# The first and the last steps of an attention stage get piece lists of their own, and late row products move from GpSimd to VectorE

**Trace summary.** How to read it: one execution, slowest core, us unless ns; L and a number is a source line. 1 busy time by engine, 2 the same in 40 slices (tenths; PEclk the granted TensorE clock), 3 DMA queues, 4 the chain that set the end, 5 groups by cost and what they waited for, 6 DMA issues and landing times. The chain is left out here.

```text
span 1039.4 us, 26947 instructions
## 1 busy us (share of the span) xinstructions
PE 896.1 (86%) x7486; PEld 718.9 (69%) x7519; DVE 829.0 (80%) x2292; ACT 728.0 (70%) x1795; POOL 589.3 (57%) x781
## 2 busy tenths in 40 slices
PE   2368999999999999999999989840999999999474
PEld 1256777776776776777777766520999999999421
DVE  2458898899899899899999887766677777777278
ACT  4766888897887888878886654630676767677356
POOL 8000345446676666667668676883466666666400
PEclk9568999999999999999999999965999999999898
DMA  1035464444435545545344455052333333332196
GB/s 56 11 95 141 95 150 94 120 104 128 125 100 137 132 115 125 128 123 131 100 123 128 126 140 139 23 136 91 97 91 100 88 97 96 92 91 74 50 254 189
DMA packets 138080, 115.22 MB, mean 111 GB/s; under 512 B 18400, under 2 KB 126564, under 8 KB 137968
## 3 DMA queue, kind: packets, MB, share of 16 engines
q1 hardware_dynamic: 120880, 92.76, 35.2%
q0 software_dynamic: 8640, 16.93, 5.1%
q10 hardware_dynamic: 8448, 4.20, 1.4%
HBM read 61.12 MB, written 52.58 MB: 109 GB/s over the span
## 5 line engine op out<-in xcount | busy, mean ns | idle before, releaser
L577 POOL TENSOR_SCALAR_AFFINE_SELECT b_PT<-b_PT 128x256 f32<-128x256 f32 (+1 forms) x384 | 193.0, 519 | 188.3 <-ACT b_PT L763 184.9
L1074 DVE TENSOR_REDUCE b_m_neg<-b_ps_m 128x2 f32<-128x512 f32 (+1 forms) x384 | 256.0, 679 | 41.5 <-PE b_ps_m L1476 22.4
L763 ACT ACTIVATE b_PT<-b_ps_s 128x512 f32<-128x512 f32 x384 | 223.9, 598 | 54.1 <-PE b_ps_s L1452 27.1
L1798 POOL DMA_INDIRECT results<-e_Y,e_X x142 | 161.3, 1136 | 101.7 <-issue 55.2
L1826 ACT ACTIVATE e_h<-e_ps,e_w 128x256 f32<-128x256 f32 x284 | 111.6, 474 | 73.6 <-PE e_ps L1899 72.5
L612 POOL DMA_INDIRECT slots<-c_pay,b_pos x128 | 128.6, 1004 | 41.1 <-issue 29.1
L1906 PE MATMUL e_ps_y<-e_w,e_h 128*128 128x128 f32 x1136 | 139.8, 277 | 0.0
L1906 PEld LDWEIGHTS e_ps_y<-e_w,e_h 128*128 128x128 f32 x1136 | 133.8, 194 | 0.0
L1476 PE MATMUL b_ps_m<-c_QK 128*128 128x256 f32 x512 | 120.6, 324 | 0.0
L1455 PE MATMUL b_ps_s<-c_QK 128*128 128x512 f32 x256 | 116.9, 467 | 1.3 <-ACT b_PT L763 1.3
L1469 PE MATMUL b_ps_m<-c_QK 128*128 128x128 f32 x512 | 97.0, 313 | 3.5 <-DMA c_QK<-qk_scr 3.5
(11 more groups left out here) (217 smaller groups left out, 2166.2 us busy)
## 6 DMA issues: line engine op xcount, KB each, us to landing
c_QK<-qk_scr SPq DMA_DIRECT2D x128, 192.0 KB
qk_scr<-b_qk_hi SPq DMA_DIRECT2D x64, 256.0 KB, 2.7
e_X<-slots SPq DMA_DIRECT2D x71, 130.0 KB, 2.3
qk_scr<-b_qk_lo SPq DMA_DIRECT2D x32, 256.0 KB, 3.0
f_G<-results SPq DMA_DIRECT2D x32, 256.0 KB, 3.5
a_X<-in_L_attn_x_dram SPq DMA_DIRECT2D x16, 256.0 KB, 6.5
x<-a_X SPq DMA_DIRECT2D x16, 256.0 KB
b_X<-x SPq DMA_DIRECT2D x32, 128.0 KB, 5.7
```

The source lines that it names most:

```text
L577: nc.gpsimd.affine_select(out=tri, in_=tri, compare_op=ALU.is_ge, fill=0.0, base=0, pattern=[[0, tri.shape[1]], [1, P]], channel_multiplie ...
L763: nc.scalar.activation(PT[:, g % 2, q % 3], ps_s[:, q % 2], ACT.Exp, scale=HD ** -0.5).then_inc(s_e, 1)
L1074: nc.vector.tensor_reduce(out, scores, AX.X, ALU.max, negate=True).then_inc(s_red, 1)
L1798: nc.gpsimd.indirect_dma_start(dram["results"][:, :], bass.IndirectOffsetOnAxis(X[:, j.of(NB_X), u, D:D + 1].bitcast(u32), 0), Y[:, n, u, ...
```

**Old kernel.**

| what | value |
|---|---|
| median of 3 runs | 1040.4 us |
| the profiled execution, its span | 1041.1 us, 1039.4 us |
| TensorE busy | 896.1 us (86%) |
| VectorE busy | 829.0 us (80%) |
| ScalarE busy | 728.0 us (70%) |
| GpSimd busy | 589.3 us (57%) |
| mean granted TensorE clock | 0.941 |
| last scatter issued, first expert matmul | 713.24 us, 726.20 us |

**Reference program.**

```python
x = x + cell(_layernorm(x), W, b, input_bias, scale)      # gates i, f, o, z; a scan over the rows; RMS norm
# then, on _layernorm(x):
q, k, v = split(xn @ w_qkv)
scores = q k^T / sqrt(8), causal;  attn = softmax(scores)
h = layernorm(xn + (attn @ v) @ w_o, g1, b1)
probs = softmax(h @ wg); topv, topi = top_k(probs, 2); topv /= topv.sum(-1)
h1 = gelu(h @ w1[e] + bb1[e]);  y = h1 @ w2[e] + bb2[e]     # for the two experts of each row
x = x + layernorm(h + moe, g2, b2)
```

**Modification.**

- `layers`: the steps up to 3 and from 32 on no longer run the odd and even lists. Each engine has a function `first` and a function `last`, a flat list of the same pieces in an order of its own. Steps 4 to 31 keep an odd and an even list, with their pieces in another order (the diff of those is left out below but for GpSimd's).
- For sequences 29, 30 and 31 the two products of `rows` run on VectorE (`late_rows`); GpSimd keeps the copy of the targets for them.
- ScalarE's casts of `w1` into the high halves (8, formerly in a row) and VectorE's low halves (8, formerly behind `tables`) are pieces of the last lists. VectorE's `tables` stands last.
- The eight paddings are issued by two queues, SyncE's and ScalarE's, four each, once GpSimd has issued its last scatter (`s_sends`); before, SyncE issued all eight as soon as their places were known.
- The waits for the scatters and the paddings to land stand at the head of the expert stage, on SyncE, and no longer at the end of `layers` on GpSimd and SyncE.
- ScalarE preloads an activation table at its start; the wait of TensorE for VectorE's preparation is moved behind its first transpositions, and `cell.diag` is made later.

```diff
+LATE = 29
...
-        s_sent = [sem(f"b_sent{k}") for k in range(RING)]
+        s_sent, s_pad = kept["s_sent"], kept["s_pad"]
+        s_sends = sem("b_sends")
...
@@ -519,11 +521,11 @@
             sync.wait_ge(s_base, 1)
-            for e in range(E):
-                row = sync.value_load(base_i[0:1, e:e + 1], min_val=0, max_val=E * REGION * TILE)
+            ends = [sync.value_load(base_i[0:1, e:e + 1], min_val=0, max_val=E * REGION * TILE) for e in range(E // 2)]
+            sync.wait_ge(s_sends, 1)
+            for row in ends:
                 sync.dma_start(dram["slots"][bass.ds(row, TILE), :].rearrange("(p u) d -> p u d", u=SUB), pads[:, :, :]).then_inc(s_pad, 16)
             sync.wait_ge(s_brow, 16 * (3 * E + 2))
-            sync.wait_ge(s_pad, 16 * (E + 1))
...
+            def clear():
+
+                ids = sorted(k.num for k in of_cell)
+                assert ids == list(range(ids[0], ids[-1] + 1))
+                pool.sem_clear(range(ids[0], ids[-1] + 1))
...
@@ -581,6 +589,10 @@
                 if not d.exists(B):
                     return
                 r = d.of(RING)
+                if d.base >= LATE:
+                    need(pool, s_sent[r], d.turn(RING) * 64)
+                    targets(LAST.index(d.base))
+                    return
                 need(pool, s_h0, d + 1)
                 need(pool, s_h, d)
...
@@ -619,37 +631,94 @@
                     sends(s, 0)
                     sends(s, 1)
                     mask(c, 0)
+                    rows(d)
+                    mask(c, 1)
                     sends(s, 2)
-                    mask(c, 1)
-                    rows(d)
                     mask(c, 2)
                     sends(s, 3)
                     mask(c, 3)
                 else:
                     sends(s, 0)
                     mask(c, 0)
+                    mask(c, 1)
+                    sends(s, 1)
                     cell_divisor(gi)
-                    sends(s, 1)
-                    mask(c, 1)
                     mask(c, 2)
                     sends(s, 2)
                     mask(c, 3)
+                    sends(s, 3)
                     rows(d)
-                    sends(s, 3)
-
-            for s in range(GROUND, STEPS_B):
+
+            def first():
+
+                tables()
+                cell_divisor(Count(0))
+                cell_divisor(Count(1))
+                cell_divisor(Count(2))
+
...
+            def last():
+
+                mask(Count(28), 0)
+                sends(Count(32), 0)
+                mask(Count(28), 1)
+                mask(Count(28), 2)
+                sends(Count(32), 1)
...
+                sends(Count(37), 1)
+                sends(Count(37), 2)
+                sends(Count(37), 3)
+                sends(Count(38), 0)
+                sends(Count(38), 1)
+                sends(Count(38), 2)
+                sends(Count(38), 3)
+                sends(Count(39), 0)
+                sends(Count(39), 1)
+                sends(Count(39), 2)
+                sends(Count(39), 3)
+                sends(Count(40), 0)
+                sends(Count(40), 1)
+                sends(Count(40), 2)
+                sends(Count(40), 3)
+
+            first()
+            for s in range(4, 32):
                 step(Count(s))
-                if s == -3:
-                    tables()
-                if s == B + 3:
-                    ids = sorted(k.num for k in of_cell)
-                    assert ids == list(range(ids[0], ids[-1] + 1))
-                    pool.sem_clear(range(ids[0], ids[-1] + 1))
-            for r in range(RING):
-                pool.wait_ge(s_sent[r], 64 * len(range(r, B, RING)))
+            last()
+            nc.gpsimd.memset(sent_mark[:, :], 0.0).then_inc(s_sends, 1)
 
         @block.scalar
...
+            act.preload_act_table_set("natural_log_exp_and_others")
             act.wait_ge(c_load, 64)
             act.wait_ge(c_prep, 4)
...
@@ -752,6 +821,12 @@
                 need(act, c_x1, g)
                 nc.scalar.activation(cell.r_rms[:, :], cell.ln_ss[:, :], ACT.Exp, scale=-0.5).then_inc(c_rms, 1)
 
+            def high(e):
+
+                act.wait_ge(s_w1, 16 * E)
+                act.wait_ge(s_s, 12 * B)
+                nc.scalar.copy(kept["w1"][:, e, 0, :], kept["w1_f"][:, e, :]).then_inc(s_w1hi, 1)
...
@@ -864,71 +939,235 @@
+            def first():
+
+                cell_root(Count(0))
+                cell_rows(Count(0))
+                weights()
+                cell_high(Count(0))
+                cell_root(Count(1))
...
+            def last():
+
+                exp(Count(28), 0)
+                exp(Count(28), 1)
+                exp(Count(28), 2)
+                exp(Count(28), 3)
+                evac_o(Count(27))
...
+                exp(Count(31), 9)
+                exp(Count(31), 10)
+                logits(Count(28))
+                exp(Count(31), 11)
+                attended(Count(30))
...
+                attended(Count(31))
+                high(4)
+                logits(Count(29))
+                high(5)
+                route_ranks(9)
+                high(6)
+                hidden(Count(30))
+                logits(Count(30))
+                route_ranks(10)
+                route_gap(10)
+                root_out(Count(31))
+                hidden(Count(31))
+                route_gap(11)
+                logits(Count(31))
+                route_ranks(11)
+                high(7)
+                route_ranks(12)
+                route_gap(12)
+
...
+            first()
+            for s in range(4, 32):
                 step(Count(s))
-                if s == -3:
-                    weights()
-                if s == B + 4:
-                    act.wait_ge(s_w1, 16 * E)
-                    act.wait_ge(s_s, 12 * B)
-                    for e in range(E):
-                        nc.scalar.copy(kept["w1"][:, e, 0, :], kept["w1_f"][:, e, :]).then_inc(s_w1hi, 1)
+            last()
+
+            act.wait_ge(s_base, 1)
+            ends = [act.value_load(base_i[0:1, e:e + 1], min_val=0, max_val=E * REGION * TILE) for e in range(E // 2, E)]
+            act.wait_ge(s_sends, 1)
+            for row in ends:
+                act.dma_start(dram["slots"][bass.ds(row, TILE), :].rearrange("(p u) d -> p u d", u=SUB), pads[:, :, :]).then_inc(s_pad, 16)
 
...
@@ -941,11 +1180,11 @@
             dve.wait_ge(c_prep, 2)
             nc.vector.tensor_scalar(cell.bias_i[:, :], cell.bias_i[:, :], 1.0 / CAP, None, ALU.mult).then_inc(c_prep, 1)
             nc.vector.tensor_scalar(cell.bias_o[:, :], cell.b_col[:, GO:GO + 1], 0.5, None, ALU.mult).then_inc(c_prep, 1)
-            nc.vector.tensor_scalar(cell.diag[:, :], ident[:, :], cell.scale_col[:, :], None, ALU.mult).then_inc(c_prep, 1)
 
             def cell_weights():
                 dve.wait_ge(c_whi, 1)
                 nc.vector.tensor_tensor(cell.w_lo[:, :], cell_w_f[:, :], cell.w_hi[:, :].bitcast(fp32), ALU.subtract).then_inc(c_prep, 1)
+                nc.vector.tensor_scalar(cell.diag[:, :], ident[:, :], cell.scale_col[:, :], None, ALU.mult).then_inc(c_prep, 1)
 
             def cell_stats(g):
...
+            def low(e):
+
+                dve.wait_ge(s_w1hi, e + 1)
+                nc.vector.tensor_tensor(kept["w1"][:, e, 1, :], kept["w1_f"][:, e, :], kept["w1"][:, e, 0, :].bitcast(fp32), ALU.subtract)
+
...
+            def late_rows(q):
+                if not q.exists(B) or q.base < LATE:
+                    return
+                r = q.of(RING)
+                need(dve, s_h0, q + 1)
+                need(dve, s_h, q)
+                nc.vector.tensor_tensor(H1[:, :, :], H0[:, :, :], g_b[:, :, :].to_broadcast([P, 2, D]), ALU.mult).then_inc(s_h1, 1)
+                need(dve, s_h1, q + 1)
+                need(dve, s_sent[r], q.turn(RING) * 64)
+                nc.vector.tensor_tensor(pay[:, r, :, :, 0:D], H1[:, :, :].unsqueeze(2).to_broadcast([P, 2, TOPK, D]),
+                                        b_b[:, :, :].unsqueeze(1).to_broadcast([P, 2, TOPK, D]), ALU.add).then_inc(s_h, 1)
 
             def columns_low(a):
...
+            def first():
+
+                cell_stats(Count(0))
+                weights()
+                cell_means(Count(0))
+                cell_shift(Count(0))
+                cell_weights()
...
+            def last():
+
+                reduce(Count(29), 6)
+                reduce(Count(29), 7)
+                rows_norm(Count(31))
+                reduce(Count(29), 8)
+                reduce(Count(29), 9)
...
+                reduce(Count(31), 9)
+                norm_o(Count(29))
+                residual_means(Count(28))
+                reduce(Count(31), 10)
+                reduce(Count(31), 11)
+                hidden_norm(Count(28))
+                route_first(8)
+                route_rest(8)
+                residual(Count(29))
+                route_second(8)
+                route_marks(8)
+                norm_o(Count(30))
```

(312 more changed lines are left out.)

452 lines of the change are left out of this document (351 added, 101 removed).

**Outcome.** The kernel now needs 1.4% more time.

The changed kernel takes 1055.14 us (median of 8 runs, 1052.02 to 1060.98), the kernel before 1041.38 us (median of 10 runs, 1040.24 to 1042.9). The ratio is 1.0138, with a 95% interval of 1.0117 to 1.0159: the change costs 14 us, where a gain of 13 us, to 1027.4 us, was forecast. The profiled execution took 1054.9 us, its span is 1053.1 us.

The account below looks back on a forecast made before the run. It took the fill as bound by a chain of short pieces between three engines, the steady steps by TensorE, the drain by GpSimd. Gains of 5 + 2 + 6 = 13 us gave 1027.4 us, range 1012 to 1041.

Parts of the forecast that it names:

- The steady steps gain 2 us: Steady steps of the first stage: TensorE's work stays, at most 37 us are open; 2 us gain, the least certain term.
- The strongest way to the other side: Steady steps: new order meets waits the old avoided, 0.6 us in each of 28 steps, 17 us, 1044 us; slower 0.14.
- The fill gains 5 us: Fill, 26 to 52 us: own lists shorten a chain of short pieces between three engines; 5 us, a fifth of that window.
- The drain gains 6 us: Drain, 679 to 715 us, end set by GpSimd: three sequences' row products, 3 x 2.0 us, leave it for VectorE.
- The passage to the experts is worth 0: Last scatter to first expert load, 9.1 us: overlapped landing waits and paddings coming behind the scatters about cancel; 0 us.
- The sum of 13 us: Whole kernel: fill 5, steady steps 2 and drain 6 us gained, to 1027.4 us; expert and combine stages keep their work.

**Why the prediction was wrong.**

The main cause of the measured outcome, a kernel that is 14 us slower (1055.1 and not 1041.4 us), is one piece of GpSimd's list for even steps: the addition that makes the cell's divisor. The change moved it behind the second mask and the second scatter, where VectorE runs the cell's state scans and output product. Those read two operands in SBUF and stand still while GpSimd's addition, which reads SBUF too, and part of the mask behind it run: in each even step from 130 to 500 us one of them takes 1.70 to 2.96 us, the output product 2503 ns where it takes 670 to 700 in the kernel before. With that piece alone moved back behind the first mask the kernel took 1040.8 us, 14.4 less; with the addition replaced where it stood by a memset of about the same length (1.27 to 1.30 us), which reads nothing, it took 1040.4 us. The same replacement in the kernel before changed nothing (ratio 0.9993, 0.9973 to 1.0013), as its addition stands beside row maxima that read PSUM. This piece is about half of what the new steady orders cost, 27 us in all (1055.1 us, and 1028.2 with the old ones); the gains of the fill and the drain make up for the other half. The Trainium skill, page "SBUF — State Buffer", section "Who interferes with whom", says that a VectorE instruction with two SBUF inputs contends with a GpSimd instruction that reads SBUF and not with one that only writes it, and that a reduce never does on this chip; the trace and these runs agree, with 2503 ns beside the addition and 649 to 695 ns for all maxima that overlap an addition or a mask of GpSimd's in the kernel before.

- *The steady steps gain 2 us* (their work stays, and TensorE is busy for 535 of 572 us). This step failed. Steps 4 to 31 took 29.0 us more (547.7 and not 518.6 us between the first exponentials of sequences 0 and 28). With the odd and even lists of before put back on all four engines, and the new fill and drain kept, the kernel took 1028.2 us. The step looked at TensorE alone and allowed for no change in how long VectorE's instructions take when their order changes. VectorE was busy for 34.6 of the 37.3 us of a pair of steps; it stood still for 2.3 us more in a pair, its idle time stayed as it was, and a pair became 2.0 us longer.
- *The strongest way to the other side: the new order of the steady steps costs 0.6 us a step, 17 us, and ends at 1044 us.* The place was right and the size too small: it was 1.0 us a step. Waits on semaphores were expected there, and half of the loss was not in waits but in instructions that grew longer. The 1044 us leave a little out as well: 1040.4 and 17, less the 11 us forecast for fill and drain, is 1046.
- *The fill gains 5 us.* The mechanism was right and the term was under-sized: the first exponential came 13.4 us earlier, at 86.5 and not 99.9 us. An estimate of a fifth of one window of 26 us was too careful, as all four windows up to 104 us are thin: TensorE had 341 matmuls behind it at 104 us and not 234.
- *The drain gains 6 us, as three sequences' row products leave GpSimd.* The direction was right and the term too large. The end of the last exponential came 3.4 us sooner behind sequence 28, but from there to the last scatter it took 36.8 us and not 35.1. The products left, but only two of the three had stood behind the last mask, and 28 scatters, 1.27 us apart, now stand there and not 24: 5.1 us of scatters for 4.2 us of products. Of the 6 us, 1.7 came.
- *The passage to the experts is worth 0.* It held: 9.3 us from the last scatter to the first expert load and not 9.1. Issuing four paddings on each queue took 1.9 and 2.3 us where 4.1 were counted.
- *The sum of 13 us.* Without the new steady orders it comes near: with the old steady lists the kernel was 12.1 us faster than the kernel before (1028.2 and 1040.3 us). That is luck: the fill gave 12.2 us and not 5, the drain 1.8 and not 6, and the steady stretch took 3.3 us more in that trace.

What stays open: from 1040.8 us with the divisor moved back to 1028.2 us with all steady lists of before there are 12.6 us more in the new steady orders. GpSimd's addition that writes the rows into the scatter's buffer (the payload addition), beside VectorE's two-input instructions, is 3.5 us of them: 1037.3 us with it replaced by memsets. The other 9 us don't come of VectorE standing still: with the payload replaced VectorE was busy for 34.2 us of a pair of 37.8, with the old lists for 34.6 of 37.4. They lie in the orders of the four engines among each other. Putting back GpSimd's two lists whole, with divisor, payload, masks and scatters, gave 1036.9 us, and which pieces of the other three hold the rest was not tried.

**What to carry to other kernels.**

A search over the order of pieces that gives each instruction a fixed duration, whatever runs beside it, can find an order that is slower on the chip: before trusting it, compare the longest and the median of each VectorE form in the two traces, not only idle times. Put GpSimd's elementwise work on SBUF beside VectorE instructions that read PSUM, above all where VectorE is as busy as here (34.6 of 37.3 us). A single large operand in SBUF isn't safe by that alone: in the kernel before the scaling of the rows, which reads one such operand and two scalars for each partition, takes 341 ns at the median and 780 in seven steady steps, each time beside two instructions of GpSimd's mask:

```profile
L1215 DVE TENSOR_SCALAR b_H<-b_R,b_mv,b_rstd x64: 328/341/795, 146.4 to 691.6; 128x128 f32<-128x128 f32 x64
```

And when a change of order touches fill, steady steps and drain at once, measure them by mile posts: here the parts were -13, +29 and -2 us, and the lists of fill and drain could be kept alone for 12 us.

**What the runs showed of the hardware that was not expected.**

A VectorE instruction that was held up did not get in at the end of the GpSimd instruction that held it: in the changed kernel the cell's output product started at 284.64 us, the addition that makes the divisor ended at 285.65 (GpSimd's spans are rough in the profile), and the product's own 0.67 us, counted back from its end, began near 286.47, an estimate. By then GpSimd had run the first of three mask instructions that it had ready (to 286.24) and nearly the second (to 286.59); the third then took 0.86 us and not 0.40. Three in a row took 1.80 us there, where three of the same kind take 1.34 elsewhere. So GpSimd's work back to back costs more than the one instruction that overlaps: 1.83 us of standing still for an addition of 1.27 us. The Trainium skill, page "SBUF — State Buffer", section "SBUF: two separate sides", has it that the one that starts first keeps the shared ports for its whole instruction and the other is blocked. The trace agrees for the product, which started 0.26 us after the addition, and adds the mask behind. One even step later a scan started at 324.26 us, behind a scatter of GpSimd's (323.75 to 324.72) but 0.49 us before the addition, and stood still all the same until the first mask instruction was nearly done: 2.96 us and not 0.68. There the order of the two starts doesn't tell which one waits.

Busy time taken off an engine is not time of the kernel at a fixed rate. Moving the divisor back took 15.6 us off VectorE's busy time (849.6 to 834.0 us) and shortened the 28 steady steps by 14.9 us; replacing the payload addition took off 15.6 us again (834.0 to 818.4) and shortened them by 3.7.
